# Packing adjacency tiles on VectorE and TensorE, with sixteen diagonals set by GpSimd, in a sparse graph-attention layer

## The diff under test

Sixteen tiles are packed among the projections, at other places than before; tiles 16, 17 and 18 are packed by VectorE in SBUF, eight passes of multiply and add over 512 columns, the first of which adds the column numbers; tiles 19 to 23 are packed by TensorE behind the projections. GpSimd sets the diagonals of tiles 0 to 15, VectorE those of the others. The first group's `count_degrees` and `find_places` follow tile 15, its `lists` tile 20. Two rows of features, not four, are fetched ahead of the first gather.

```diff
--- before.py
+++ after.py
@@ -46,8 +46,10 @@
 
     ORDER = [15, 12, 7, 13, 3, 10, 2, 9, 11, 0, 14, 5, 4, 8, 1, 6] + [GT + i for i in (2, 11, 12, 8, 4, 3, 10, 13, 1, 0, 5, 6, 14, 9, 7, 15)]
     CAP = [CAPS[i % GT] for i in ORDER]
-    EARLY = 20
-    BETWEEN = 4
+    EARLY = GT
+    BETWEEN = 8
+    BY_DVE = [16, 17, 18]
+    BY_PE = [t for t in range(T) if t not in BY_DVE]
     FIRST_LATE = EARLY + BETWEEN
     BUFFERS = 8
     PARTS = 4
@@ -93,6 +95,8 @@
     RESULTS = 5
     X_AHEAD = 2
     LAG = 7
+    PLACES_AT = 19
+    LISTS_AFTER = 20
     WEIGHTS_AT = 12
     SORT_AT = 9
     ORDER_AT = 11
@@ -165,6 +169,8 @@
         inv = sb("inv", [P, SIDES, H])
         oT_sb = sb("oT_sb", [P, HC, P])
         joined_sb = sb("joined_sb", [P, RESULTS, D])
+        columns = oT_sb[:].rearrange("p c q -> p (c q)")
+        packed_sb = joined_sb[:, 0:BANK // D, :].rearrange("p a d -> p (a d)")
         lnv = sb("lnv", [P, SIDES, 1])
         rs4 = sb("rs4", [P, SIDES, 1])
         less = sb("less", [P, SIDES, 1])
@@ -217,6 +223,10 @@
         column_ok = sem("column_ok")
         column_in = sem("column_in")
         adj_used = sem("adj_used")
+        adj_used_dve = sem("adj_used_dve")
+        columns_ok = sem("columns_ok")
+        diag_early = sem("diag_early")
+        summed = sem("summed")
         kv_copied = sem("kv_copied")
         order_out = sem("order_out")
         order_in = sem("order_in")
@@ -348,7 +358,13 @@
 
         def scans(n):
 
-            return [t for t in range(EARLY) if n == (2 + 5 * t // 4 if t < GT else 22 + 2 * (t - GT))]
+            return [t for t in BY_PE if t < EARLY and n == 1 + 9 * t // 8]
+
+        def unpacked(engine, t):
+
+            engine.wait_ge(adj_used, sum(e <= t for e in BY_PE))
+            if any(e <= t for e in BY_DVE):
+                engine.wait_ge(adj_used_dve, sum(e <= t for e in BY_DVE))
 
         def late_tile(v):
 
@@ -363,8 +379,10 @@
                                  wsrc[:, c * P:(c + 1) * P, :].rearrange("h p k -> p h k")).then_inc(landed, 16)
 
             def load_adj(t):
-                if LAST_USE[t] >= 0:
-                    sp.wait_ge(adj_used, LAST_USE[t] + 1)
+                if LAST_USE[t] in BY_DVE:
+                    sp.wait_ge(adj_used_dve, BY_DVE.index(LAST_USE[t]) + 1)
+                elif LAST_USE[t] >= 0:
+                    sp.wait_ge(adj_used, BY_PE.index(LAST_USE[t]) + 1)
                 for part in range(PARTS):
                     m = slice(part * N // PARTS, (part + 1) * N // PARTS)
                     sp.dma_start(adj_buffer(t)[:, m], adj_t[t, :, m]).then_inc(adj_in[BUFFER[t]], 16)
@@ -424,7 +442,15 @@
 
             nc.gpsimd.affine_select(out=before[:], in_=before[:], compare_op=ALU.is_gt, fill=-1.0, base=0,
                                     pattern=[[1, P]], channel_multiplier=-1).then_inc(sort_consts, 1)
+            nc.gpsimd.iota(columns, [[1, BANK]], base=0, channel_multiplier=0,
+                           allow_small_or_imprecise_dtypes=True).then_inc(columns_ok, 1)
             nc.gpsimd.memset(spare[:, (BUFFERS - 2) * N:], 0.0).then_inc(arena_zero, 1)
+
+            for t in range(GT):
+                pool.wait_ge(adj_in[BUFFER[t]], USES[t] * PARTS * 16)
+                d = adj_buffer(t)[:, t * P:(t + 1) * P]
+                nc.gpsimd.affine_select(out=d, in_=d, compare_op=ALU.not_equal, fill=1.0, base=0,
+                                        pattern=[[-1, P]], channel_multiplier=1).then_inc(diag_early, 1)
 
             def write_order(g):
 
@@ -461,7 +487,8 @@
             def fetch(t):
 
                 place = ORDER[t]
-                pool.wait_ge(adj_used, SCANNED[t])
+                if SCANNED[t]:
+                    unpacked(pool, SCANNED[t] - 1)
                 if ROOM[t][1]:
                     pool.wait_ge(pv_ps, ROOM[t][1])
                 for a in range(CAP[t]):
@@ -483,7 +510,7 @@
                 return GT - 1 if t < GT - 1 and last >= GT else last
 
             asked = 0
-            for t in range(SIDES):
+            for t in range(2):
                 fetch_x(t)
                 asked += 1
             rows_stored()
@@ -510,12 +537,16 @@
 
             def pack(t):
 
-                pe.wait_ge(diag_ok, t + 1)
-                if t >= 2:
-                    pe.wait_ge(keys_ok, t - 1)
-                if t == GT + 2:
+                i = BY_PE.index(t)
+                if t < GT:
+                    pe.wait_ge(diag_early, t + 1)
+                else:
+                    pe.wait_ge(diag_ok, t - GT + 1)
+                if i >= 2:
+                    pe.wait_ge(keys_ok, BY_PE[i - 2] + 1)
+                if t > GT:
                     pe.wait_ge(rank_ok, 1)
-                packed_ps = banks[PACK + t % 2][:]
+                packed_ps = banks[PACK + i % 2][:]
                 halves = adj_buffer(t).bitcast(bf16).rearrange("p (m two) -> p m two", two=2)
                 for k in range(DIGITS):
                     last = nc.tensor.matmul(packed_ps, digit[:, k, :], halves[:, k * BANK:(k + 1) * BANK, 1],
@@ -562,9 +593,9 @@
                     if t == 0:
                         pe.wait_ge(column_in, 16)
                     pack(t)
-                if GT in scans(n):
+                if n == PLACES_AT:
                     pe.wait_ge(sort_consts, 4)
-                    pe.wait_ge(keys_ok, GT + 1)
+                    pe.wait_ge(keys_ok, GT)
                     places(0)
 
             def turned(t):
@@ -612,7 +643,8 @@
                 last.then_inc(y_ps, 1)
 
             for t in range(EARLY, FIRST_LATE):
-                pack(t)
+                if t in BY_PE:
+                    pack(t)
             pe.wait_ge(wq_in, 16 * DC)
             pe.wait_ge(wo_in, 16)
             pe.wait_ge(kv_copied, 2 * T)
@@ -860,11 +892,34 @@
                 d = adj_buffer(t)[:, t * P:(t + 1) * P]
                 nc.vector.tensor_tensor(d, d, ident[:], ALU.max).then_inc(diag_ok, 1)
 
+            def pack(t):
+
+                done = BY_DVE.index(t) * DIGITS
+                if t < GT:
+                    dve.wait_ge(diag_early, t + 1)
+                else:
+                    dve.wait_ge(diag_ok, t - GT + 1)
+                dve.wait_ge(columns_ok, 1)
+                dve.wait_ge(keys_ok, t)
+                for k in range(DIGITS):
+                    if k:
+                        dve.wait_ge(summed, done + k)
+                    last = nc.vector.scalar_tensor_tensor(out=packed_sb, in0=adj_buffer(t)[:, k * BANK:(k + 1) * BANK],
+                                                          scalar=float(KEY << k), in1=packed_sb if k else columns,
+                                                          op0=ALU.mult, op1=ALU.add).then_inc(summed, 1)
+                dve.wait_ge(summed, done + DIGITS)
+                dve.sem_inc(adj_used_dve, 1)
+
             def largest(t):
 
-                dve.wait_ge(packed, t + 1)
+                if t in BY_DVE:
+                    pack(t)
+                    whole = packed_sb
+                else:
+                    dve.wait_ge(packed, BY_PE.index(t) + 1)
+                    whole = banks[PACK + BY_PE.index(t) % 2][:]
                 for e in range(SEGS):
-                    last = nc.vector.max(keys[:, t % BATCH, e * 8:(e + 1) * 8], banks[PACK + t % 2][:, e * SEG:(e + 1) * SEG])
+                    last = nc.vector.max(keys[:, t % BATCH, e * 8:(e + 1) * 8], whole[:, e * SEG:(e + 1) * SEG])
                 last.then_inc(keys_ok, 1)
 
             def decode(i, size=BATCH):
@@ -962,22 +1017,21 @@
 
             def scan(t):
 
-                if t + 1 < T:
+                if GT <= t < T - 1:
                     itself(t + 1)
                 largest(t)
                 if t % BATCH == BATCH - 1:
                     decode(t // BATCH)
 
-            itself(0)
             for t in range(EARLY):
                 scan(t)
-                if t == GT - 1:
-                    count_degrees(0)
-                if t == GT:
-                    find_places(0)
-            lists(0)
+            count_degrees(0)
+            find_places(0)
+            itself(GT)
             for t in range(EARLY, FIRST_LATE):
                 scan(t)
+                if t == LISTS_AFTER:
+                    lists(0)
 
             def score(t):
```

## What the kernel has to compute

```python
adj = jnp.maximum(adjacency_matrix, jnp.eye(n))
keys, queries, values = (jnp.einsum('nj,hjk->hnk', x, W) for W in (Wks, Wqs, Wvs))
atts = jnp.einsum('hqk,hmk->hqm', queries, keys) / key_dim ** 0.5
atts = jax.nn.softmax(atts - 1e+16 * (1.0 - adj)[None], axis=-1)
x = _layernorm(x + jnp.einsum('hqm,hmk,hko->qo', atts, values, Wo), axis=-1)
```

## The kernel as it stood

| | us |
|---|---|
| median of three runs | 516.06 |
| time of the profiled execution | 517.99 |
| its span in the profile | 516.2 |
| TensorE matmul busy (x1569) | 407.2 |
| VectorE busy (x801) | 316.9 |
| ScalarE busy (x481) | 164.8 |
| GpSimd busy (x226) | 236.5 |

### One profiled run, no edit

One profiled execution on the slowest core, in us unless ns is written; L12 is line 12 of the kernel. 1 busy time (PEld: TensorE's weight loads), 2 busy tenths in 40 slices (PEclk: granted clock), 3 DMA queues, 4 the chain that ended last, 5 costly groups with the idle time before them and its releaser, 6 DMA issues. The chain is left out here.

```text
span 516.2 us, 5411 instructions
## 1 busy us (share of the span) xinstructions
PE 407.2 (79%) x1569; PEld 234.5 (45%) x1582; DVE 316.9 (61%) x801; ACT 164.8 (32%) x481; POOL 236.5 (46%) x226
## 2 busy tenths in 40 slices
PE   5987999978979998687699319497795984399970
PEld 2433444433434443364456117365573752277660
DVE  1103425151450355877997999788996964999930
ACT  2322222221323320032235203434463550223680
POOL 2000000000037125775067778788787777787320
PEclk9998999997989999799799759978998896579995
DMA  9999999999999999999996503887678795757010
GB/s 289 378 413 409 410 412 409 379 321 402 397 412 377 396 394 410 404 407 406 406 338 231 159 7 116 262 272 249 216 243 271 222 311 171 237 185 252 30 40 14
DMA packets 55119, 150.46 MB, mean 291 GB/s; under 512 B 14942, under 2 KB 20062, under 8 KB 55088
## 3 DMA queue, kind: packets, MB, share of 16 engines
q1 hardware_dynamic: 25376, 69.35, 35.0%
q0 software_dynamic: 20640, 59.90, 34.4%
q10 hardware_dynamic: 9072, 20.84, 10.4%
HBM read 137.64 MB, written 21.25 MB: 308 GB/s over the span
## 5 line engine op out<-in xcount | busy, mean ns | idle before, releaser
L469 POOL DMA_INDIRECT arena<-kv_table,near x114 | 126.9, 1113 | 58.6 <-issue 33.8
L545 PE MATMUL bank<-w,xT 128*128 128x512 f32 x256 | 119.3, 611 | 1.6 <-DMA w<-in_L_gnn_Wks_dram 1.6
L598 PE MATMUL bank<-ident,arena 128*128 128x128 f32 x456 | 65.1, 301 | 55.1 <-DVE arena L1042 54.8
L433 POOL DMA_INDIRECT order_table<-rec,rank x32 | 32.5, 1015 | 153.6 <-DVE rank L948 144.4
L598 PEld LDWEIGHTS bank<-ident,arena 128*128 128x128 f32 x456 | 58.5, 157 | 62.9 <-issue 58.7
L996 DVE TENSOR_TENSOR row<-arena,bank 128x1024 f32<-128x1024 f32 (+5 forms) x34 | 65.8, 1935 | 21.6 <-DMA arena<-kv_table,near 16.6
L861 DVE TENSOR_TENSOR arena<-arena,ident 128x128 f32<-128x128 f32 x32 | 9.2, 287 | 110.6 <-DMA arena<-in_adj_dram 110.6
L521 PE MATMUL bank<-arena,digit 128*128 128x512 bf16 x243 | 65.3, 411 | 12.1 <-DVE arena L861 11.2
L583 PE MATMUL bank<-w,xT 128*128 128x512 f32 x128 | 67.9, 656 | 6.3 <-DVE lg L1027 5.3
L545 PEld LDWEIGHTS bank<-w,xT 128*128 128x128 f32 x256 | 48.1, 198 | 50.9 <-issue 50.9
L1042 DVE TENSOR_TENSOR arena<-arena,pr 128x1536 f32<-128x1536 f32 (+2 forms) x48 | 67.0, 1422 | 1.1
(11 more groups left out here) (87 smaller groups left out, 337.7 us busy)
## 6 DMA issues: line engine op xcount, KB each, us to landing
arena<-in_adj_dram SPq DMA_DIRECT2D x128, 512.0 KB, 18.1
kv_table<-row ACTq DMA_DIRECT2D x32, 512.0 KB, 7.4
row_x<-in_x_dram ACTq DMA_DIRECT2D x31, 128.0 KB, 7.1
arena<-kv_table,near POOLq DMA_INDIRECT x114, 5.5
w<-in_L_gnn_Wks_dram SPq DMA_DIRECT2D x2, 256.0 KB, 4.1
w<-in_L_gnn_Wvs_dram SPq DMA_DIRECT2D x2, 256.0 KB, 4.9
w<-in_L_gnn_Wqs_dram SPq DMA_DIRECT2D x2, 256.0 KB, 17.7
wo_sb<-in_L_gnn_Wo_dram SPq DMA_DIRECT2D x1, 512.0 KB, 8.3
```

The lines of the kernel that those rows point to most:

```text
L433: nc.gpsimd.indirect_dma_start(order[:, :], bass.IndirectOffsetOnAxis(ap=rank[:, i:i + 1], axis=0), rec[:, i, :], None).then_inc(order_out ...
L469: nc.gpsimd.indirect_dma_start(gathered(t)[:, a, :], None, kv[:, :], bass.IndirectOffsetOnAxis(ap=near[:, place, 1 + a:2 + a], axis=0), bo ...
L545: last = nc.tensor.matmul(banks[KV + 2 * (n % 2) + j][:], xT[:, n % 2, c, :], w[:, c, j * HK:(j + 1) * HK], start=(c == 0), stop=(c == DC ...
L598: last = nc.tensor.matmul(banks[OT_PS[t % 2]][:, k * P:(k + 1) * P], v[:, a, HK + k * P:HK + (k + 1) * P], ident[:], start=(a == 0 and k = ...
```

## Measured

Run time stayed within half a per cent, up by 0.49%.

The changed kernel takes 518.93 us (median of 20 runs, 516.18 to 521.22); the kernel before, run beside it, 516.16 us (20 runs, 514.08 to 519.07). The ratio is 1.0049, 95% interval 1.003 to 1.0068: slower by about half a per cent, where a gain was forecast.

A forecast was written before the change was run, and what follows sets the result against it. The prediction took the kernel to be bound by DMA up to the last adjacency tile. Most of some 8 us of earlier decoding would be lost again, leaving 3 us: 516 - 3 = 513 us, range 505 to 519 us.

The forecast's parts named there:

- up to the last adjacency tile the kernel is bound by a full DMA: From 160 to 240 us: DMA engines busy for 1.03 of the windows, at 390 and 407 GB/s; bytes unchanged.
- TensorE is relieved of some 8 us among the projections: Between the projections: four packs leave, each costing TensorE 1.98 us for eight large matmuls, so some 8 us.
- VectorE's packing: VectorE gains three packs of eight passes, an estimated 5.5 us each, set into time in which it waits for data.
- of which one pack comes back behind them: Behind the projections: of the some 8 us taken from TensorE between them, one pack returns.
- most of the 8 us of decoding would be done ahead of the first gather: Ahead of the first gather, at 198.06 us before: most of the decoding, 8 us, would be done by then.
- Tile 24 did arrive early enough, as forecast: Around the last table store: adjacency data runs ahead of the projections, so tile 24 lands before that store.
- 3 us would remain once tile 24 is early: Eight iterations after the early decoding wait for one tile each from a full DMA; of the gain, 3 us remain.
- The way to the other side that I named: Tiles 24 to 31: earlier gathers take bandwidth, last tile 4 us later, 520 us; slower by over 0.5% had chance 0.20.

## Review

### Why the prediction was wrong

The forecast was 513 us (505 to 519 us); measured were 518.93 us, and 516.16 us before. The time lies just inside the range, but the direction was wrong: slower by a ratio of 1.0049 (1.003 to 1.0068), where a gain of 3 us was forecast.

The main cause of the loss is one detail of the change: tile 19 is packed behind the projections, and the first group's `lists` follow it. With that pack put back behind projection 28, the lists following it and all else as changed, the kernel took 516.37 us, against 518.79 us as changed and 515.97 us before on the same chip; its ratio to the kernel before is 1.0011 (0.9987 to 1.0034), and that of the changed kernel 1.0051 (1.0028 to 1.0074); the intervals overlap a little, from 1.0028 to 1.0034, over 12 runs each. Putting back the old places of the other packs did not help (519.12 us), and neither did giving VectorE's three packs back to TensorE (525.9 us).

Right: up to the last adjacency tile the kernel is bound by a full DMA. In ten traces of nine kernels, 239 to 242 us lie behind that tile, whatever came ahead of it, and 2.1 MB of added transfers cost the changed kernel about 6 us. The full DMA does not hold for the last stretch: VectorE waits for tile 28 but not for tiles 29 and 30, in all ten, and over 260 to 275 us the DMA moved 355 GB/s before the change. The Trainium skill ("DMA: Bandwidth & Descriptors", "Rules for kernel authors") says that transfers issued from different engines share the same 16 DMA engines and interleave; the trace before agrees: it has 408 GB/s over 190 to 200 us, where adjacency loads go with the last table stores, and 407 GB/s over 220 to 240 us, where they go with gathers.

Right: TensorE is relieved of some 8 us among the projections. The projections end at 180.9 us instead of 188.5 us, 7.6 us earlier (6.2 us in the second trace of the changed kernel). VectorE's packing was put at 5.5 us a tile and took 5.74 us (5.05 + 0.69 for the eight passes of tile 16), in time in which it had waited for data. With those three packs on TensorE again, the changed kernel took 525.9 us, 7.1 us more.

Wrong, and the step that failed: "of which one pack comes back behind them", and, from it, that most of the 8 us of decoding would be done ahead of the first gather. I counted tile 19's pack as 2 us. But tiles are decoded four at a time, and a late tile 19 takes the decoding of 16 to 19 along with it (6.9 us), which holds back tile 21's diagonal; TensorE waits 5.84 us for that and runs its next pack in 3.59 us instead of 1.98 us, at a granted clock of 0.76 over those 10 us. The row of packs, from the end of the projections to the end of tile 23's pack, takes 18.6 us instead of 8.8 us. 9.8 us come back, more than the 7.6 us that were won, so the row ends 2.2 us later than before (3.3 us in the second trace). Tile 24 did arrive early enough, as forecast (VectorE no longer waits for it), but nothing could use that: the decoding of tiles 20 to 23 starts at 200.48 us, 4.9 us behind the first gather and not ahead of it, and the first score, VectorE's first pass of the second stage, comes at 207.59 and 208.62 us in the two traces, where it came at 208.34 us before. So the forecast gain is not there; a first score that is hardly later than before does not yet explain a loss.

Wrong too: that 3 us would remain once tile 24 is early. With tile 19's pack put back, which takes the decoding out of the row, VectorE waits 5.69 us for tile 24 instead, the first score comes 8.0 us behind that tile, and the time is that of the kernel before. The first score comes behind both the row and tile 24, and the two lie within a few microseconds of each other; shortening one shows the other. It comes behind tile 24 only because VectorE's program sets that tile's diagonal ahead of tile 23's keys; the decoding in between uses nothing of tile 24.

The way to the other side that I named, earlier gathers that take bandwidth from tiles 24 to 31, gave nearly the measured time (520 us), but no run shows it as the cause: in the changed kernel VectorE does not wait for tile 24 at all. Gathers do seem to slow tile 24: with them held until it had landed, it followed tile 23 by 5.1 us instead of 6.8 us. But holding them made the kernel with tile 19's pack put back slower, 1.0077 of the time before instead of 1.0011. In the changed kernel itself the gathers were not held.

Not settled is by which path tile 19's late pack costs its 2 to 3 us. One path is the load of tile 26, which can't start until tile 24 is packed. VectorE waits 0.89 and 3.40 us for tile 26 in two traces of the changed kernel, and not at all before or with tile 19's pack put back; over 200 to 220 us the DMA moves 388 and 353 GB/s there, against 406 and 405 GB/s. But with tile 24's pack put ahead of the first queries that wait was gone and the DMA full again (405 GB/s), and the time did not return (1.0073). The other path is VectorE's, through the end of the row and the first score. That run fits it (first score at 208.74 us), but the first scores of single traces scatter by as much as the loss. And with the old places of the other packs put back, the row ended 3.2 us earlier than before the change (194.15 us), VectorE waited 8.45 us for tile 24, in the one trace taken, and the kernel took 519.12 us all the same; so a late row does not look like the only way to the loss. Both paths stay open. Whether GpSimd's diagonals are worth anything was not tried by themselves; with them, and with tile 19's pack put back, the kernel is as fast as before.

### What to carry to other kernels

When work is moved behind a stage, look at what hangs on it: here one pack of 2 us in a batch of four pulled a decoding of 6.9 us and a wait of 5.84 us behind it. In a stage bound by a full DMA, relieving engines that wait for data gave nothing by itself here (1.0011 of the time before, with tile 19's pack put back). What did cost time was serial work that ended late and held back the next requests: where the row of packs ended latest (206.5 us, against 197.3 us before, with three more packs on TensorE ahead of it), the DMA fell to 257 GB/s over 200 to 220 us and the kernel was 7.1 us slower than as changed. Look, too, at what an engine's program puts ahead of ready work: here a decoding stood behind a tile that it did not use. Where the effect is half a per cent, do not read it off two traces: here the trace of the slower kernel was the shorter one, by 0.8 us.

### What the hardware showed that was not expected

Adding 2.1 MB of transfers from HBM to HBM cost about 6 us in one kernel and 11 to 13 us in another that differs in one pack and the place of its lists, where 5 us were foreseen for the transfer at 400 GB/s. Single executions of one kernel on one chip spread over 5 us (516.76 to 522.1 us, 12 runs as changed), and two traces of it differ by 5.5 us at the last adjacency tile, though they are 1.0 us apart at the first score: 2.5 us more arise at tile 26 and 2.2 us more at the last tile, and in between the two run in step.
